# Mixture of experts on eight cores: who subtracts the high part of the activations

**Trace summary.** One profiled execution on the slowest core, in us unless ns is written; L12 is line 12 of the kernel. 1 busy time (PEld: TensorE's weight loads), 2 busy tenths in 40 slices (PEclk: granted clock), 3 DMA queues, 4 the chain that ended last, 5 costly groups with the idle time before them and its releaser, 6 DMA issues.

```text
span 390.4 us, 6936 instructions; the slowest of 8 cores (386.1 to 390.4 us)
## 1 busy us (share of the span) xinstructions
PE 352.4 (90%) x2365; PEld 253.5 (65%) x2365; DVE 280.8 (72%) x670; ACT 262.9 (67%) x549; POOL 244.5 (63%) x300
## 2 busy tenths in 40 slices
PE   5887989999998989999999999999976998895996
PEld 4665756666663666656777777776545666485885
DVE  4789888887734677988668676677447774484896
ACT  2778878888621556897887978876237997461762
POOL 4475797774597544489788788777326110892353
PEclk9699999999999998999999999999999999997799
DMA  6550000000001002333233231110043000000000
GB/s 160 131 75 15 2 0 3 0 3 2 1 3 54 27 3 81 107 111 107 62 102 103 60 108 56 53 54 0 2 158 166 2 2 2 1 2 2 2 2 14
DMA packets 29028, 17.89 MB, mean 46 GB/s; under 512 B 3704, under 2 KB 27712, under 8 KB 28992
## 3 DMA queue, kind: packets, MB, share of 16 engines
q1 hardware_dynamic: 28848, 17.44, 16.1%
q10 hardware_dynamic: 144, 0.00, 0.0%
HBM read 17.30 MB, written 0.13 MB: 45 GB/s over the span
## 4 chain that ended last, share of the span: by engine, by line
PE 50%; DVE 18%; ACT 17%; issue 8%; POOL 3%; DMA 2%; SPq 0%; POOLq 0%; DVEq 0%; ACTq 0%
PE ps L290 10%; PE ps L292 9%; PE ps L291 9%; ACT a_prob L767 5%; PE ps L1111 3%; ACT a_prob L2088 3%; PE ps L1084 3%; PE ps L1094 2%; DMA a_prob<-in_L_attn_w_kv 2%; DVE f_val L2417 2%; DVE a_norm L857 2%; DVE f_gate L2412 1%; PE ps L1721 1%; DVE f_hid L1838 1%; ACT f_hh L1794 1%
## 5 line engine op out<-in xcount | busy, mean ns | idle before, releaser
L1678 POOL TENSOR_TENSOR f_hl<-f_hid,f_hh 128x1024 fp32r<-128x1024 f32 x19 | 54.0, 2840 | 12.3 <-ACT f_hh L1794 12.3
L1842 DVE TENSOR_TENSOR f_hl<-f_hid,f_hh 128x1024 fp32r<-128x1024 f32 x19 | 38.7, 2037 | 28.3 <-ACT f_hh L1794 28.3
L1673 POOL TENSOR_TENSOR f_wl<-f_raw,f_wh 128x1024 fp32r<-128x1024 f32 (+1 forms) x23 | 47.8, 2079 | 17.1 <-ACT f_wh L1787 15.9
L1821 ACT ACTIVATE f_act_h<-ps 128x512 f32<-128x512 f32 x80 | 47.2, 596 | 15.4 <-PE ps L292 15.1
L1838 DVE TENSOR_TENSOR f_hid<-f_act_h,ps 128x1024 f32<-128x1024 f32 x40 | 46.8, 1209 | 0.4 <-PE ps L1721 0.4
L629 POOL TENSOR_SCALAR a_prob<-a_prob,a_rsum 128x130 f32<-128x130 f32 (+1 forms) x64 | 33.6, 541 | 18.6 <-DVE a_rsum L935 18.6
L290 PE MATMUL ps<-f_xh,f_wh 128*128 128x512 f32 (+1 forms) x112 | 44.8, 400 | 0.1
L291 PE MATMUL ps<-f_xh,f_wl 128*128 128x512 f32 (+1 forms) x112 | 42.1, 375 | 0.0
L292 PE MATMUL ps<-f_xl,f_wh 128*128 128x512 f32 (+1 forms) x112 | 41.9, 374 | 0.0
L1794 ACT ACTIVATE f_hh<-f_hid 128x1024 fp32r<-128x1024 f32 x38 | 40.1, 1057 | 2.4 <-DVE f_hid L1838 2.4
L767 ACT ACTIVATE a_prob<-a_prob,a_nmax 128x130 f32<-128x130 f32 (+3 forms) x64 | 35.3, 555 | 8.9 <-DVE a_nmax L923 8.9
(11 more groups left out here) (379 smaller groups left out, 908.1 us busy)
## 6 DMA issues: line engine op xcount, KB each, us to landing
f_raw<-in_expert_gates SPq DMA_DIRECT2D x20, 256.0 KB, 3.1
f_raw<-in_expert_downs SPq DMA_DIRECT2D x20, 256.0 KB, 3.4
f_dense<-in_dense_pairs SPq DMA_DIRECT2D x4, 768.0 KB, 8.1
a_prob<-in_L_attn_w_kv SPq DMA_DIRECT2D x4, 256.0 KB, 7.7
a_prob<-in_L_attn_w_q SPq DMA_DIRECT2D x2, 256.0 KB, 6.1
a_prob<-in_L_attn_w_out SPq DMA_DIRECT2D x1, 512.0 KB, 4.8
x_resid<-in_x SPq DMA_DIRECT2D x2, 128.0 KB, 3.3
a_wqkv<-in_L_attn_w_qkv SPq DMA_DIRECT2D x1, 192.0 KB
```

The costliest lines, as they stand in the source:

```text
L1673: pool.tensor_tensor(wl[n % WR][:, cols, :], raw[n % WR][:, cols, :], wh[n % WR][:, cols, :].bitcast(F32), ALU.subtract).then_inc(s["low_o ...
L1678: pool.tensor_tensor(hl[u % (R // 2)][:], hid[u % (R // 2)][:], hh[u % (R // 2)][:].bitcast(F32), ALU.subtract).then_inc(s["hl_odd"], 1)
L1821: act.activation(act_h[p % RA // 2][:, p % 2, :], k.bank(HB[p % len(HB)]), ACT.Silu).then_inc(s["act_done"], 1)
L1842: v.tensor_tensor(hl[u % (R // 2)][:], hid[u % (R // 2)][:], hh[u % (R // 2)][:].bitcast(F32), ALU.subtract).then_inc(s["hl_even"], 1)
```

**Old kernel.**

| what | before |
|---|---|
| profiled execution, span | 391.69 us, 390.4 us |
| spans of the eight cores | 386.1 to 390.4 us |
| TensorE matmul busy | 352.4 us (90%) |
| VectorE, ScalarE, GpSimd busy | 280.8, 262.9, 244.5 us |
| low parts of activations on VectorE | 19, 38.7 us, mean 2037 ns |
| low parts of activations on GpSimd | 19, 54.0 us, mean 2840 ns |
| low parts of weights on GpSimd | 23, 47.8 us, mean 2079 ns |
| `weigh` on VectorE | 40, 46.8 us, mean 1209 ns |
| TensorE busy from 199 to 267 us | 68.00 of 68.00 us |
| granted TensorE clock, 165 to 290 us | 1.00 |

**Task.**

```python
logits = x @ router_w.T + expert_bias[None, :]
probs = sigmoid(logits)
top_w, top_idx = top_k(probs, 8)
top_w = top_w / (sum(top_w) + 1e-09) * 2.5
combine = zeros((T, 160)).at[arange(T)[:, None], top_idx].set(top_w)
h1 = silu(einsum('th,eih->eti', x, w_gate))        # 64 hidden values per expert
h1w = h1 * combine.T[:, :, None]
routed = einsum('eti,ehi->th', h1w, w_down)
```

**Modification.** VectorE computes `low` for both units of a block, one after the other, after both `weigh` calls; GpSimd keeps only the low parts of the weights.

```diff
@@ gpsimd @@
-                def low(u):
-                    pool.wait_ge(s["hh_done"], u + 1)
-                    pool.tensor_tensor(hl[u % (R // 2)][:], hid[u % (R // 2)][:], hh[u % (R // 2)][:].bitcast(F32), ALU.subtract).then_inc(s["hl_odd"], 1)
...
                 for w in range(STEPS):
                     if w % PER_BLOCK == 2 and w // PER_BLOCK + 2 < LOADS - 1:
                         weights_low(w // PER_BLOCK + 2)
-                    i = w - LEAD
-                    if 0 <= i < PAIRS and i % PER_BLOCK == PER_BLOCK - 1 and not direct(i):
-                        low(i // 2)
@@ vector @@
                 def low(u):
                     v.wait_ge(s["hh_done"], u + 1)
-                    v.tensor_tensor(hl[u % (R // 2)][:], hid[u % (R // 2)][:], hh[u % (R // 2)][:].bitcast(F32), ALU.subtract).then_inc(s["hl_even"], 1)
+                    v.tensor_tensor(hl[u % (R // 2)][:], hid[u % (R // 2)][:], hh[u % (R // 2)][:].bitcast(F32),
+                                    ALU.subtract).then_inc(s["hl_odd" if u % 2 else "hl_even"], 1)
...
                 for blk in range(BLOCKS):
                     weigh(2 * blk)
                     weigh(2 * blk + 1)
                     if blk < DIRECT:
                         low(2 * blk)
+                        low(2 * blk + 1)
```

**Outcome.** Slower: a run takes 0.79% more time than it did.

The changed kernel takes 394.49 us, the median of 7 runs (393.34 to 395.04), against 391.4 us for the kernel before in 7 runs (389.56 to 391.88). The ratio is 1.0079 with a 95% interval of 1.0058 to 1.0100: slower by 3.1 us. The profiled execution took 394.52 us; its slowest core is now core 2, with a span of 393.3 us (before, it was core 5).

What follows compares the result with a forecast made beforehand. The prediction took TensorE to bound the kernel where the change acts. Its losses of 0.4 (block 3), 1.2 (block 8), 1.2 (block 13) and 0.7 us (end) sum to 3.5 us; it forecast 394.8 us, 8 times in 10 between 393.2 and 396.0.

Steps and rivals of the forecast that it cites:

- Relieving GpSimd gives nothing where TensorE is always busy: From 199 to 267 us, where TensorE is always busy, less GpSimd work gains nothing unless VectorE makes TensorE wait.
- VectorE's new load fits into the 6.1 us of a block, and the weighing starts 1.2 to 1.3 us later: In each block VectorE needs 5.7 of 6.1 us, but the first weighing starts 1.2 to 1.3 us later.
- 1.2 us at block 8 and the same at block 13: At these two turnings of the routing table, TensorE waits for the later first weighing and loses 1.2 us each.
- 0.4 us at block 3, because GpSimd's missing low parts shorten VectorE's contended ones: At block 3's turning, TensorE already waited 0.84 us; shorter contended low parts on VectorE leave only 0.4 us more.
- 0.7 us at the end: The last combine comes 1.2 to 1.3 us later, about 0.6 us of it absorbed: 0.7 us lost.
- The way to the other side: First blocks and tail: relief of VectorE's low parts outweighs added instructions, turnings find slack; 390.4 us, faster by over 0.2%: 0.05.

**Why the prediction was right.**

The prediction gave 394.8 us with a range of 393.2 to 396.0 (391.4 and its sum of 3.5 us would make 394.9); the measured median is 394.49 us, 3.1 us over the kernel before. For the expert stage, measured from the second combine to the stage's end, the sum was 3.5 us, and the stage lost 3.3 (116.06 to 119.38 us). The path and the sign were right. The terms were off by 0.06 to 0.2 us each, in both directions, and that they add up so well is partly luck, above all at block 3.

**The main cause.** TensorE, which bounds this stage, waits at the three turnings of the routing table for the first weighing of the block, and the second low part on VectorE stands in front of that weighing. Each turning now has a wait of 1.06 us ahead of it. The kernel before took 391.38 us beside the following ones. From the changed kernel, with only the turning moved one pair later it took 390.45 us, and with only the second low part moved behind the first weighing of the next block 391.61 us, both with all 38 low parts on VectorE. With just the second low parts of the three blocks ahead of a turning given back to GpSimd it took 391.2 us; with only those three on VectorE and the other sixteen on GpSimd the stage took 119.48 us, as slow as with all nineteen moved.

**"Relieving GpSimd gives nothing where TensorE is always busy."** Right. GpSimd's busy time fell from 244.5 to 190.5 us, and over the three blocks without a turning (combine 14 to 17) the time is 17.62 us before and 17.63 after. Moving the sixteen low parts that stand before no turning changed the stage by 0.1 us (116.06 to 115.98).

**"VectorE's new load fits into the 6.1 us of a block, and the weighing starts 1.2 to 1.3 us later."** The load fits, and the delay is 1.13 us. The prediction took 1.22 us, the shortest single subtraction, for the added one. Measured at block 8, the weighing starts 2.38 us after its block's combine instead of 1.25, and the pair takes 3.24 us where one took 2.10: an added instruction behind another costs 1.14 us, since its start overlaps the end of the one ahead by 0.08 us.

**"1.2 us at block 8 and the same at block 13."** Measured 1.13 and 1.14 us, by the same 0.08. The prediction gave the turning "almost no slack"; it had none. In the kernel before it starts 0.14 us after the end of the weighing (214.16 - 214.02), in the changed one 0.15 us (215.59 - 215.44), so the whole delay of 1.13 us came through, although the trace before shows no wait there.

**"0.4 us at block 3, because GpSimd's missing low parts shorten VectorE's contended ones."** From the combine of block 2 to that of block 4, with the turning between, the loss was only 0.20 us, but 0.37 us had been lost before, from the combine of block 1 to that of block 2, which the prediction had at nothing. The 0.57 us are the sum of three parts: 0.37 us at the combine of block 2, a loss of 1.14 us from the second low part ahead of the turning, and 0.94 us gained by relief of VectorE in blocks 0 and 1. From the combine of block 2 to that of block 4 the changed kernel takes 13.70 us and the one with the three low parts given back to GpSimd 12.56, which is the 1.14; the kernel before takes 13.50, which is 0.94 more than that one. The relief shows in the subtractions: before, the first three low parts on VectorE took 2.08, 3.01 and 3.03 us (8.12 in all) on core 2; after, the first three pairs took 3.22, 2.66 and 3.25 us, so six subtractions take 9.13 us. The Trainium skill, page "SBUF — State Buffer", section "SBUF: two separate sides", says that VectorE and GpSimd share one pair of ports as an exclusive lock, which whoever starts first holds for the whole instruction; for a VectorE instruction with two inputs in SBUF, as here, this holds against a GpSimd instruction that reads SBUF. This trace agrees within 0.13 us: at block 8 before, GpSimd held on for 1.01 us after VectorE's subtraction had started (209.39 + 2.40 - 210.78), and that subtraction took 2.10 us against 1.01 + 1.22 = 2.23. GpSimd's row, core 5:

```profile
209.39 2.40 POOL L1673 TENSOR_TENSOR f_wl<-f_raw,f_wh 128x1024 fp32r<-128x1024 f32 x1 [0.33 <-ACT f_wh L1787]
```

**"0.7 us at the end."** Measured 0.50 us, over the stretch from the combine of block 17 to the stage's end. The last combine came 1.04 us later on core 2, and of that 0.54 us was absorbed, since TensorE no longer waited for the last odd low part: before, the products on the two sides of that wait start 0.63 us apart, after, 0.22. The direction and the mechanism were right, and the delay was again a little smaller than taken.

**The way to the other side**, relief outweighing the added instructions at 390.4 us, did not come. Relief was worth 0.94 us in one place, against losses of 0.37, 1.14, 1.13 and 1.14 and 0.5 us at the end. With the turning one pair later, relief and the remaining losses nearly cancel: the stage took 115.79 us against 116.06, and the kernel stood at 0.9987 of the time before (0.9964 to 1.0010), no difference that is clear of noise.

The whole program lost 3.1 us by its timed runs (interval 2.3 to 3.9 from the ratio) and the stage 3.3, so nothing behind the stage gave anything back that could be seen.

**What to carry to other kernels.**

When work is moved to an engine off the critical path, its busy share says only that the work fits; ask which instruction now stands behind it in the queue, and who waits for that one. A wait that occurs only three times in twenty blocks (here 1.06 us each) escapes the look at a typical block. That a row shows no wait does not mean that there is slack: in the kernel before, the turning of block 8 showed none and still started 0.14 us after the weighing it depends on, as good as the 0.15 us in the changed kernel, where it had to wait. Compare the start with the end of what it waits for. The loss could be cured with the work left on VectorE, by moving one line: the low part behind the weighing (391.61 us), or the turning one pair later (390.45 us). Neither was clearly faster than the kernel before (391.38 us).

**What the runs showed of the hardware.**

In the kernel with only the second low parts of blocks 2, 7 and 12 on VectorE, and the other sixteen on GpSimd, TensorE waited 1.95 to 1.99 us ahead of the turning in block 3 on all eight cores, and on three of them (3, 5 and 7) its granted clock then fell from 1.00 to 0.50, the 1.2 GHz level, for some 3.4 us. Windows view of core 5 in that kernel, before, in and after the slow stretch; TensorE's clock is the third number from the right:

```profile
180.00:182.00 2.00, 0.11 (x3) 0.14 (x3) 2.00 (x3) 1.06 (x1) 0.84 (x1) 1.00 0.79 234
183.00:186.40 3.40, 3.40 (x10) 2.62 (x9) 1.23 (x1) 2.91 (x5) 0.53 (x1) 0.50 0.46 134
186.50:190.00 3.50, 3.50 (x18) 2.46 (x17) 2.22 (x2) 1.76 (x3) 2.41 (x1) 1.00 0.04 12
```

Those three cores took 5.4 us from the turning to the next combine, the other five 3.85 us, so the drop cost 1.55 us on top of the wait. The waits of 1.06 us, three on every core of the changed kernel, were not followed by a drop before the stage's end in its profiled execution. The drop may be why that kernel's time (395.38 us against 391.38, and 1.28% by the ratio, which is 5.0 us) stands further off than the 3.4 us that its stage lost on most cores; that the other timed executions had such drops is not shown. Why three cores and not the others is open: their waits were no longer.
